# Transformer block with routed experts: another order of routing work in the set-up

## The edit

VectorE's loop over the four units is written out. The first unit's places now come after two of the third unit's eight statistics, the second unit's after two steps of the third's moments. The rest of these moments, and the fourth unit's statistics and moments, follow the second unit's places; the first step of the tile list comes next, and only then the third unit's logits. On TensorE the first three of eight groups of weight transposes move ahead of the third unit's rows, and the second unit's count comes between them and those rows. On ScalarE the same three weight copies move from the third unit to the second, and that unit's gates come ahead of the third unit's normalising.

```diff
@@ -807,12 +807,14 @@
             for u in range(U1):
                 for g in UNITS[u][1]:
                     take_rows(g, bank[6 + g % 2])
-                if u == U1 - 2:
+                if u == 1:
                     for n in range(3):
                         take_weights(n)
+                    take_gates(u)
                 if u + 1 < U1:
                     normalise_unit(u + 1)
-                    take_gates(u)
+                    if u != 1:
+                        take_gates(u)
             for n in range(3, 8):
                 take_weights(n)
             prepare_bias()
@@ -1420,25 +1422,33 @@
                 finish(unit_moments(u))
             dve.wait_ge(router_w_loaded, 48)
             dve.wait_ge(const_ready, 2)
-            for u in range(U1):
-                take_logits(u, bank[5])
-                finish(choose(u))
-                if u + 2 < U1:
-                    finish(unit_measures(u + 2))
-                if u + 1 < U1:
-                    finish(place_rows(u, bank[4]))
-                if u + 2 < U1:
-                    finish(unit_moments(u + 2))
-                if u == 1:
-                    name_tiles()
-                    dve.wait_ge(const_ready, 3)
-                    finish(seek_tiles(0, 0, next_row[0]))
-                    finish(order_tiles(0, 0, bank[3]))
-                    finish(write_table(0, 0, bank[3]))
-                if u == 2:
-                    link(dve.tensor_copy(reached[:, :], next_row[0][:, :]))
-                    for n in range(3):
-                        split_weights(n)
+            take_logits(0, bank[5])
+            finish(choose(0))
+            third = unit_measures(2)
+            go_on(third, 2)
+            finish(place_rows(0, bank[4]))
+            finish(third)
+            take_logits(1, bank[5])
+            finish(choose(1))
+            third = unit_moments(2)
+            go_on(third, 2)
+            finish(place_rows(1, bank[4]))
+            finish(third)
+            finish(unit_measures(3))
+            finish(unit_moments(3))
+            name_tiles()
+            dve.wait_ge(const_ready, 3)
+            finish(seek_tiles(0, 0, next_row[0]))
+            finish(order_tiles(0, 0, bank[3]))
+            finish(write_table(0, 0, bank[3]))
+            take_logits(2, bank[5])
+            finish(choose(2))
+            finish(place_rows(2, bank[4]))
+            link(dve.tensor_copy(reached[:, :], next_row[0][:, :]))
+            for n in range(3):
+                split_weights(n)
+            take_logits(3, bank[5])
+            finish(choose(3))
             for n in range(3, 6):
                 split_weights(n)
             dve.wait_ge(w2_loaded, 32)
@@ -1762,20 +1772,23 @@
             pe.wait_ge(router_w_loaded, 48)
             for u in range(U1):
                 batches = UNITS[u][1]
+                if u == 2:
+                    for n in range(3):
+                        prepare_weights(n)
+                    pe.wait_ge(places_taken, 1)
+                    count(1, bank[4])
                 for n, g in enumerate(batches):
                     wait(pe, xt_taken, g - 1)
                     transpose_rows(g, xr0[:, g * QT:(g + 1) * QT, :], bank[6 + g % 2])
                     if n == 0 and u > 0:
                         pe.wait_ge(logits_taken, u)
-                    if n == (1 if u == U1 - 1 else 0) and u > 0:
+                    if (u, n) in ((1, 0), (3, 1)):
                         wait(pe, places_taken, u - 1)
                         count(u - 1, bank[4])
                     if n > 0:
                         logits(g - 1, bank[5], (n - 1) * QT * EXPERTS)
                 logits(batches[-1], bank[5], (len(batches) - 1) * QT * EXPERTS)
                 if u == 2:
-                    for n in range(3):
-                        prepare_weights(n)
                     order_tiles(0, 0, bank[3])
                     list_tiles(0, 0, bank[3])
             for n in range(3, 8):
```

## The program it belongs to

```python
def _router(x, Wr, br, top_k=2):
    logits = jnp.einsum('bsd,de->bse', x, Wr) + br
    _, top_idx = jax.lax.top_k(logits, top_k)
    mask = jnp.any(top_idx[..., None] == jnp.arange(num_experts), axis=-2)
    weights = jax.nn.softmax(jnp.where(mask, logits, NEG_INF), axis=-1)
    return (weights, top_idx, mask)
...
for e in range(num_experts):
    h = jax.nn.relu(jnp.einsum('bsd,dh->bsh', x, W1[e]) + b1[e])
    y = jnp.einsum('bsh,hd->bsd', h, W2[e]) + b2[e]
    out = out + y * (weights[:, :, e] * mask[:, :, e])[:, :, None]
...
x = x + 0.5 * _L0_ffn_ref(_layernorm(x, axis=-1), ...)
x = x + _L0_attn_ref(_layernorm(x, axis=-1), ...)
x = x + 0.5 * _L0_ffn_ref(_layernorm(x, axis=-1), ...)   # x is (8, 512, 128)
```

## Where the time went without the edit

| | before |
|---|---|
| median of 3 runs | 1111.38 us (1110.78 to 1112.42) |
| the profiled execution | 1114.96 us, span 1113.2 us |
| TensorE busy | 986.9 us, 89% of the span |
| VectorE busy | 848.7 us, 76% |
| ScalarE busy | 730.8 us, 66% |
| GpSimd busy | 286.4 us, 26% |
| granted TensorE clock, mean | 0.961 |

### One profiled run, no edit

How to read it: one execution, slowest core, us unless ns; L and a number is a source line. 1 busy time by engine, 2 the same in 40 slices (tenths; PEclk the granted TensorE clock), 3 DMA queues, 4 the chain that set the end, 5 groups by cost and what they waited for, 6 DMA issues and landing times.

```text
span 1113.2 us, 24619 instructions
## 1 busy us (share of the span) xinstructions
PE 986.9 (89%) x7677; PEld 816.9 (73%) x7677; DVE 848.7 (76%) x3091; ACT 730.8 (66%) x2018; POOL 286.4 (26%) x316
## 2 busy tenths in 40 slices
PE   3435699987999999999999999999999997978994
PEld 3435699986777787777777777777777776867994
DVE  7534489855877878978978978978878887866786
ACT  4312367755777787787787777877777775535672
POOL 3657100023301101122222221220100202464554
PEclk9987699989999999999999999999999999988997
DMA  9223265541201211211212112111101113444676
GB/s 260 71 87 105 76 191 162 158 122 43 43 27 37 42 30 29 41 46 36 45 40 45 35 41 45 43 39 35 46 21 32 39 60 101 119 130 136 178 225 183
DMA packets 90625, 90.26 MB, mean 81 GB/s; under 512 B 30080, under 2 KB 66848, under 8 KB 90496
## 3 DMA queue, kind: packets, MB, share of 16 engines
q1 hardware_dynamic: 77296, 67.79, 21.7%
q0 software_dynamic: 8640, 18.76, 6.7%
q10 hardware_dynamic: 4560, 2.12, 0.7%
HBM read 63.95 MB, written 24.67 MB: 80 GB/s over the span
## 4 chain that ended last, share of the span: by engine, by line
PE 73%; DVE 13%; another core or an unknown queue 5%; issue 4%; ACT 2%; DMA 2%; SPq 0%; DVEq 0%; POOL 0%; POOLq 0%; ACTq 0%
PE psum L1633 12%; PE psum L1663 11%; PE psum L1543 9%; PE psum L1514 7%; PE psum L1512 7%; PE psum L1513 6%; PE psum L1644 6%; PE psum L1671 5%; PE psum L1648 5%; PE psum L1652 2%; DVE arena L1248 2%; PE psum L1521 1%; DVE bn L859 1%; DVE arena L1267 1%
## 5 line engine op out<-in xcount | busy, mean ns | idle before, releaser
L754 ACT ACTIVATE arena<-arena,neg_max 128x512 f32<-128x512 f32 (+3 forms) x512 | 281.0, 551 | 53.4 <-DVE neg_max L1248 48.0
L1248 DVE CUSTOM_DVE_ANT_0 arena<-psum,causal 128x512 f32<-128x512 f32 (+3 forms) x512 | 225.0, 487 | 29.9 <-PE psum L1633 22.0
L1543 PE MATMUL psum<-w_sb,arena 128*128 x1248 | 163.9, 284 | 16.9 <-issue 16.5
L1543 PEld LDWEIGHTS psum<-w_sb,arena 128*128 128x128 f32 x1248 | 155.4, 200 | 20.1 <-issue 19.9
L712 ACT ACTIVATE arena<-psum,b_t 128x256 f32<-128x256 f32 x312 | 123.9, 476 | 69.5 <-PE psum L1514 46.6
L596 POOL DMA_INDIRECT arena<-y_tiles,y_at x64 | 60.6, 947 | 361.8 <-PE psum L1633 210.8
L1663 PE MATMUL psum<-arena 128*64 128x512 f32 (+3 forms) x1024 | 152.0, 439 | 0.4 <-issue 0.4
L577 POOL DMA_INDIRECT x_slots<-xr,slot x64 | 61.9, 967 | 260.1 <-DVE slot L984 124.5
L761 ACT ACTIVATE arena<-psum 128x512 f32<-128x512 f32 x128 | 75.5, 590 | 78.1 <-PE psum L1644 74.1
L1663 PEld LDWEIGHTS psum<-arena 128*64 128x64 f32 x1024 | 68.0, 136 | 77.8 <-issue 59.9
L1261 DVE COPY arena<-psum 128x512 f32<-128x512 f32 x128 | 88.5, 691 | 27.8 <-PE psum L1648 23.2
(11 more groups left out here) (221 smaller groups left out, 2254.8 us busy)
## 6 DMA issues: line engine op xcount, KB each, us to landing
w_raw<-in_L_ffn_W_dram SPq DMA_DIRECT2D x78, 256.0 KB
arena<-inv_dram SPq DMA_DIRECT2D x128, 128.0 KB
xg<-x_slots SPq DMA_DIRECT2D x78, 144.0 KB
y_tiles<-y_sb SPq DMA_DIRECT2D x39, 128.0 KB, 1.7
arena<-y_rows SPq DMA_DIRECT2D x16, 256.0 KB, 3.4
x_slots<-blank SPq DMA_DIRECT2D x18, 144.0 KB
out_dram<-xs ACTq DMA_DIRECT2D x8, 256.0 KB
y_rows<-y_sb,y_tok POOLq DMA_INDIRECT x78
```

Of the source, the lines that this page charges most:

```text
L754: ins = act.activation(prob_tile(i, h, t), prob_tile(i, h, t), ACT.Exp, scale=-1.0, bias=neg_max[i % 2][:, h, t:t + 1], accum_out=row_sum[ ...
L1248: ins = dve.tensor_tensor_reduce(out=prob_tile(i, h, t), in0=score_tile(t)[:, h, :], in1=causal[:, SEQ - (t + 1) * P:SEQ], scale=-1.0, sca ...
L1543: ins = pe.matmul(Y_BANKS[n % 2][:, r * D:(r + 1) * D], h_t[n % 2][:, k, r * P:(r + 1) * P], w2_sb[:, bass.ds(e * (CHUNKS * D) + k * D, D) ...
```

## Timing with the edit

The edit hardly moved the run time (+0.41%).

The changed kernel took 1118.37 us (median of 35 runs, 1115.52 to 1121.40), the kernel before 1113.62 us (median of 35 runs, 1110.08 to 1117.78). The ratio is 1.0041, with a 95% interval of 1.0032 to 1.0050: slower by some 4.7 us.

The account below looks back on a forecast made before the run. GpSimd's sixty-four serial row stores were taken to bound the kernel up to about 120 us. Burst two starting 4.6 us earlier (1.2 + 3.70, less a pause) gave 1111.4 - 4.6 = 1106.8 us, range 1101.0 to 1112.3 us.

Parts of the forecast that it names:

- What bounds the set-up: Up to about 120 us, GpSimd's sixty-four row stores bind; what the last burst gains should reach the end nearly whole.
- The first two bursts: GpSimd's stores for units one and two: burst one starts about 1.2 us earlier, burst two about 4.6 us earlier.
- That burst three moves along with burst two and its gap of 5.19 us stays: GpSimd's third burst keeps its 5.19 us idle time behind burst two, so the 4.6 us gain carries over.
- The lower bound of the forecast: 1101.0 us: the third unit's slots also come in time for burst three, saving up to 5 us more.
- The strongest way to the other side: Joined bursts one and two stall third unit's logits until burst two ends; slots about 2 us later, 1113.5 us; slower 0.14.

## Looking back

### Why the prediction was wrong

**The main cause.** Placing the second unit early makes its burst of sixteen stores follow the first burst after 0.84 us instead of 3.70. Late in a row of such stores VectorE makes almost no progress: it crawls, with idle times of 0.44 to 1.72 us ahead of operations of 0.17 us, and in the end stands still. In the kernel before, that began at 44.20 us, when only the third unit's choice and a wait were left; with the change it began at 36.30 us, over the fourth unit's moments (twenty small operations on the rows' statistics), which took 14.4 us instead of 3.8. So the third burst started 5.05 us later and the last one 5.06 us later. With only the second unit's places moved early the kernel was slower by 0.60% (0.41 to 0.80%), with only the first unit's it was at 0.9990 (0.9976 to 1.0004), and with VectorE's old order beside the new order on TensorE and ScalarE at 0.9996 (0.9982 to 1.0009). With the changed order kept and GpSimd's second burst held back until 35.55 us, the same moments took 3.9 us and the ratio to the kernel before was 1.0008 (0.9987 to 1.0029).

**How the 5 us come about.** VectorE is set free some 3 us behind the last store of the second burst. Before, that was at 57.48 us, and nothing but the third unit's places was left. With the change it was at 53.63 us, 3.85 us sooner, but the rest of the list (until 58.41 us), the choice (until 61.89 us) and the count still had to be done, 8.91 us until the places began at 62.54 us. 8.91 - 3.85 is 5.06 us, which is by how much the last burst and, within 0.2 us, the end of the last wait moved.

**What bounds the set-up: right.** The forecast said that the last burst's end sets when the experts can run on, and that its shift reaches the end whole. The last burst came 5.06 us later, the wait behind it ended 5.2 us later, and the medians differ by 4.75 us.

**The first two bursts: right.** Forecast were 1.2 and 4.6 us earlier; measured were 1.41 and 4.15 us. The forecast had the second unit's slots ready before the first burst ends; they came at 30.37 us, 0.56 us behind its end at 29.81 us, hence the pause of 0.84 us where 0.30 us, the one between two stores, was reckoned with.

**That burst three moves along with burst two and its gap of 5.19 us stays: the step that failed.** The gap became 14.41 us, so the 4.15 us won at the second burst turned into 5.05 us lost at the third. The 6.56 us wait ahead of the third unit's places, which ended near the end of the second burst, had been read as if it alone tied the third burst to the second. It was the tail of a longer stretch in which VectorE crawled, visible in the same trace (operations of 0.23 us with up to 1.18 us of idle time between them from 44 us on). The question that was not asked is what VectorE would still have to do when that stretch comes sooner: the fourth unit's moments (3.8 us at full speed), the list (5.3 us, 38.12 to 43.41 us before) and the choice (3.5 us). The lower bound of the forecast went further on the same step: it took the gap to close.

**The strongest way to the other side: right in kind, short in size, and wrong in what it held up.** It said that with bursts one and two joined a stall would last until burst two is over and bring the third unit's slots about 2 us later, 1113.5 us in all. They came 5.05 us later. It was not the third unit's logits that were held (TensorE had them at 41.25 us) but VectorE's own work. And the stall over the first burst, which this way took to end with the burst, ended at 28.24 us in the changed kernel, 1.6 us ahead of the burst's end. The forecast gave 0.14 to slower.

**What stays open.** Why stores that GpSimd issues hold up the other engines was not settled. The runs show that it is no wait for data: the moments need only results of VectorE itself. Nor did the operations become longer: nearly all kept their 0.17 us. The Trainium skill, "SBUF — State Buffer", section "SBUF: two separate sides", says that VectorE and GpSimd share a pair of ports as an exclusive lock, while TensorE and ScalarE never wait on anyone there. The traces do not bear this out as the reason: GpSimd kept its 1.26 us from store to store while VectorE crawled, and ScalarE stood still too: 8.47 us until 87.67 us in the changed kernel, again 2.8 us behind the end of a burst's last store, although the transposes that it waited for were done at 79.45 us. The Trainium skill, "Runtime: NRT & Kernel Launch", section "Instruction fetch mechanics", says that engines fetch their instructions by DMA in blocks and that this is mostly hidden. The traces show such blocks, in two queues of the kind instruction (64 packets with 1.05 MB and 65 with 0.53 MB in a run). A supply of instructions held up by the stores would fit a free run followed by a crawl, but what moved when speaks against late blocks as the reason. These are all the DMA queues that moved anything between 45 and 57 us in the changed kernel:

```profile
## 3 DMA queue, kind: packets, MB, share of 16 engines
q0 software_dynamic: 177, 0.37, 8.8%
```

No instruction block landed there, yet VectorE crawled until 50.43 us, stood still until 53.63 us and then ran at full speed. That semaphores alone are slow is not the whole of it either. VectorE's operations without a wait of their own did follow at once in the crawl (37.53 us behind 37.45 us), but in the last burst TensorE crawled too, in matmuls between which the kernel has no wait. These are from the kernel before:

```profile
109.63 0.37 PE L1543 MATMUL psum<-w_sb,arena 128*128 x1 [2.42 <-issue]
111.04 0.37 PE L1543 MATMUL psum<-w_sb,arena 128*128 x1 [1.03 <-issue]
```

No run was made to separate these; the mechanism stays open.

### What to carry to other kernels

Issuing a burst of indirect stores (their rows go to places read from a table) earlier can lose time if much of the work for the next burst still lies ahead; look at what every engine has left at the moment when the burst ends, not at the gap in the queue. A gap between two bursts can be what lets the other engines run: try each early start alone, and keep the ones that don't close such a gap. When one wait in a trace ends a fixed time behind a burst, look for the slow stretch ahead of it, and ask which work will stand in it after the change.

### What the runs showed of the hardware

During a row of indirect stores of 128 rows from GpSimd (mostly 1.26 us from one to the next) VectorE first ran at full speed and then crawled or stood still. With a pause of 3.70 us ahead of the second burst it ran freely for 9.4 us of it (until 44.20 us), with 0.84 us for 5.7 us (36.30 us), with 0.30 us for 3.0 us (34.39 us), with 5.90 us for 8.1 us (43.62 us), and with 10.67 us for 7.9 us (48.35 us, when its work was done but for counts that were ready 0.5 us later and that it took at 59.66 us). So a pause gave free running back, but one beyond 3.70 us gave no more.

The engines were not caught at the same time. In the changed kernel TensorE ran sixteen matmuls from 37.83 to 41.25 us in 3.42 us, as it had run sixteen like them from 18.12 us on, while VectorE crawled; with the second burst held back to 40.50 us TensorE ran until 53.4 us, 5 us longer than VectorE, while ScalarE left transposes that were ready at 51.86 us until 81.50 us.

Where VectorE or ScalarE stood still in the second to fourth burst, it mostly resumed about 3 us behind the end of the last store: 57.48 against 54.71 us, 82.60 against 79.87 and 120.19 against 116.95 us in the kernel before, 53.63 against 50.54, 87.67 against 84.84 and 125.39 against 122.18 us in the changed one. It was otherwise with the second burst held back to 40.50 us (VectorE at 59.66 us, 0.7 us ahead of the end at 60.38 us, ScalarE at 81.50 us, 0.5 us ahead of the end at 81.96 us) and over the first burst (VectorE at 32.39 us, 1.3 us behind the end at 31.10 us, in the kernel before; at 28.24 us, 1.6 us ahead of the end at 29.81 us, in the changed one). So the 3 us are a habit of these traces and no rule.
